# Paired translation matrices, a later load of one weight set, and joined statistics in a spline FFN layer

**Trace summary.** How to read it: one execution, slowest core, us unless ns; L and a number is a source line. 1 busy time by engine, 2 the same in 40 slices (tenths; PEclk the granted TensorE clock), 3 DMA queues, 4 the chain that set the end, 5 groups by cost and what they waited for, 6 DMA issues and landing times. The chain is left out here.

```text
span 1377.1 us, 22266 instructions; the slowest of 8 cores (1357.6 to 1377.1 us)
## 1 busy us (share of the span) xinstructions
PE 1201.6 (87%) x6936; PEld 599.6 (44%) x6936; DVE 648.8 (47%) x1098; ACT 570.1 (41%) x755; POOL 237.3 (17%) x247
## 2 busy tenths in 40 slices
PE   2889999999999999999899989847988885899931
PEld 1444555555555555555555554422333332453411
DVE  2662333333333343333444456763877883333516
ACT  2664333333333333333433333564766763231312
POOL 0001000010000110001200112330433441131422
PEclk9899999999999999999999999978999998899975
DMA  8754843377444684346756768642778849786483
GB/s 193 232 175 77 118 82 67 69 117 127 62 74 75 106 128 72 66 85 96 124 102 109 117 117 292 233 163 54 231 234 286 278 152 278 235 269 224 163 279 150
DMA packets 213150, 210.39 MB, mean 153 GB/s; under 512 B 140944, under 2 KB 175632, under 8 KB 206640
## 3 DMA queue, kind: packets, MB, share of 16 engines
q1 hardware_dynamic: 187024, 153.39, 40.1%
q0 software_dynamic: 26016, 55.59, 21.6%
HBM read 166.46 MB, written 43.25 MB: 152 GB/s over the span
## 5 line engine op out<-in xcount | busy, mean ns | idle before, releaser
L640 PE MATMUL pq<-x2T,wqk 128*128 128x512 bf16 x1536 | 358.5, 379 | 0.0
L1088 DVE TENSOR_REDUCE nmax<-pscore 128x1 f32<-128x256 f32 (+7 forms) x128 | 173.7, 1357 | 199.5 <-PE pscore L933 199.5
L1063 ACT ACTIVATE probs<-pscore,nmax 128x256 bf16<-128x256 f32 (+7 forms) x128 | 156.2, 1220 | 210.6 <-DVE nmax L1088 204.6
L640 PE MATMUL pq<-wvsb,x2T 128*128 128x512 bf16 x1024 | 242.5, 385 | 1.1 <-DVE x2T L701 1.1
L640 PEld LDWEIGHTS pq<-x2T,wqk 128*128 128x128 bf16 x1536 | 146.5, 98 | 148.2
L640 PEld LDWEIGHTS pq<-wvsb,x2T 128*128 128x128 bf16 x1024 | 99.3, 99 | 108.6 <-issue 7.7
L1111 DVE RECIPROCAL rsum<-pout 128x1 f32<-128x1 f32 x128 | 21.6, 169 | 202.6 <-PE pout L988 202.5
L607 POOL DMA_DIRECT2D wqk<-wqk x56 | 29.6, 529 | 493.0 <-PE pscore L933 360.9
L2074 DVE TENSOR_TENSOR gact<-gsil,pu 128x512 bf16<-128x512 bf16 x136 | 91.4, 683 | 26.4 <-ACT gsil L1940 11.1
L652 ACT ACTIVATE kT<-pq,bqkvsb 128x512 bf16<-128x512 f32 x64 | 44.0, 687 | 132.4 <-PE pq L640 132.4
L1625 POOL DMA_INDIRECT act_d<-gact,idxsb x68 | 69.9, 1027 | 139.2 <-DVE gact L2074 138.6
(11 more groups left out here) (163 smaller groups left out, 1463.3 us busy)
## 6 DMA issues: line engine op xcount, KB each, us to landing
xt<-x_row SPq DMA_DIRECT2D x16, 1024.0 KB, 6.4
act<-act_d SPq DMA_DIRECT2D x16, 1024.0 KB, 9.3
wqk<-wqk POOLq DMA_DIRECT2D x56, 256.0 KB, 4.5
xtD<-x_row SPq DMA_DIRECT2D x8, 1024.0 KB, 10.3
xmid<-xtD SPq DMA_DIRECT2D x8, 1024.0 KB, 7.8
gtp<-g_tp SPq DMA_DIRECT2D x34, 240.0 KB, 4.8
wvsb<-wv POOLq DMA_DIRECT2D x24, 256.0 KB, 6.2
dlr<-d_lr SPq DMA_DIRECT2D x8, 768.0 KB, 8.1
```

The lines of the kernel that those rows point to most:

```text
L640: mm = t.matmul(pq[bank(n)][:, :], lhs, rhs, start=(hc == 0), stop=(hc == 15))
L1063: s.activation(P[n % 2][:, 0:w], ps[:, 0:w], AF.Exp, bias=nm[:, n % 2:n % 2 + 1], scale=1.0).then_inc(p_ev, 1)
L1088: v.tensor_reduce(nm[:, n % 2:n % 2 + 1], ps[:, 0:w], op=ALU.max, axis=AX.X, negate=True).then_inc(mx_ev, 1)
```

**Starting point.**

| what | value |
|---|---|
| median of 3 runs (range) | 1378.85 us (1378.66 to 1379.63) |
| the profiled execution | 1378.69 us, span 1377.1 us on core 5 |
| spans of the 8 cores | 1357.6 to 1377.1 us |
| PE, DVE, ACT, POOL busy | 87%, 47%, 41%, 17% |
| last projection matmul starts (L1224) | 909.3 us |
| first instruction behind the projection (L2039) | 932.69 us |
| first cell sums of pass 0 (L1777) | 1183.8 us |
| last group of turns at the end begins (L1852, half 0) | 1343.07 us |
| probsT transposes by DMA in attention (L865), to landing | 2.3 / 3.5 / 8.6 us (min / median / max) |
| half set of residual rows by POOL (L1654), mean | 2.441 us for 1024 columns |
| final stores out<-xz, to landing | 3.8 us for 1024 KB |
| translation matrices dtr, 16 loads, to landing | 2.7 / 5.5 / 11.8 us |

**Computes.**

```python
x = x + _layernorm(_L0_attn_ref(_layernorm(x), w_qkv, b_qkv, w_out, b_out))
x = x + _layernorm(_L0_ffn_ref(_layernorm(x), gate_cp, up_cp, down_cp))
# x is (4, 2048, 2048) f32, 16 heads, causal attention
# FFN: gate_w, up_w (8192, 2048) and down_w (2048, 8192) are cubic (Catmull-Rom)
# interpolations of about 130,000 control points each;
# down_w @ (silu(gate_w @ x) * (up_w @ x))
```

**Patch.** The projection's transposes leave PE and ACT: the SP queue issues one transposing DMA for each tile of xn, straight into xy, and the block ends when all have landed. The translation matrices of two groups lie in one array of up to 17 matrices and are loaded together, four loads in a pass. The down set of group 4 is issued behind all eight act blocks of pass 0, no longer between the fifth and the sixth. In pass 1 PE turns each group's output rows while they are in SBUF (turn_rows), DVE takes their statistics, and mean and deviation of the last four tiles no longer come from the y loaded back. At the end ACT adds the shift to the residual, one DVE instruction multiplies y by the scale and adds it (six of eight half tiles; two go by ACT and POOL), and the last four tiles are stored in eight halves. A few lines of bookkeeping are left out here.

```diff
         n0, steps = best
-        trans.append([[(s, i) for i, (t, s, _) in enumerate(steps) if t == half] for half in range(2)])
-        tr[g, :, :128 * len(steps)] = np.concatenate([m for _, _, m in steps], axis=1)
+        base = sum(len(h) for h in trans[g - 1]) if g % 2 else 0
+        trans.append([[(s, base + i) for i, (t, s, _) in enumerate(steps) if t == half] for half in range(2)])
+        tr[g // 2, :, 128 * base:128 * (base + len(steps))] = np.concatenate([m for _, _, m in steps], axis=1)
...
                         ).then_inc(yp_ld[to % 2], 16)
+        def turn(to):
+            y.wait_ge(norm_b, to + 1 if to < 7 else 9)
+            y.dma_start_transpose(out=AP(xy, to * 128, [[16 * TPC, 128], [TPC, 16], [1, 128]]),
+                                  in_=xn[to % 2][:, :]).then_inc(f_turn[to % 2], 16)
...
                         in_=xt[to % 3][:, :]).then_inc(dx_st[to % 3], 16)
-            if 1 <= to and to + 2 < 8:
-                y.wait_ge(norm_b, to)
-                load(to + 2)
+            if to >= 1:
+                turn(to - 1)
+                if to + 2 < 8:
+                    load(to + 2)
+        turn(7)
+        for i in range(2):
+            y.wait_ge(f_turn[i], 16 * 4)
...
     def _(t):
-        def transposes(to):
-            t.wait_ge(norm_b, to + 1)
-            for hc in range(16):
-                if to == 7 and hc == 8:
-                    t.wait_ge(norm_b, 9)
-                if hc % 8 == 0 and to >= 1:
-                    t.wait_ge(tr_ev, 2 * (to - 1) + hc // 8 + 1)
-                mm = t.matmul(ptr[hc // 8][:, (hc % 8) * 128:(hc % 8) * 128 + 128],
-                              xn[to % 2][:, hc * 128:hc * 128 + 128], ident[:, :],
-                              is_transpose=True, start=(hc % 8 == 0), stop=(hc % 8 == 7))
-                if hc % 8 == 7:
-                    mm.then_inc(tr_mm, 1)
...
                 mm.then_inc(o_mm, 1)
-                if to >= 2 and q == 3:
-                    transposes(to - 2)
-        transposes(6)
-        transposes(7)
...
     def _(s):
-        def store_features(to):
-            for g in range(2):
-                s.wait_ge(tr_mm, 2 * to + g + 1)
-                s.copy(AP(xy, (g * 8) * TPC + to * 128, [[16 * TPC, 128], [TPC, 8], [1, 128]]),
-                       ptr[g][:, :]).then_inc(tr_ev, 1)
...
             if to >= 2:
-                s.wait_ge(tr_mm, 2 * (to - 1))
+                s.wait_ge(f_turn[to % 2], 16 * (to // 2))
...
                              bias=m[:, 4:5], scale=m[:, 3:4]).then_inc(norm_a, 1)
-            if to >= 2:
-                store_features(to - 2)
...
                 second(to - 1, 14 * to)
-        store_features(6)
         second(7, 105)
-        store_features(7)
...
 pt = banks(*[(f"ptF{i}", 1024, BF16) for i in range(8)])
+LAST = [(to, half) for half in range(2) for to in range(4, 8)]
+BY_POOL = (1, 6)
...
         def down_trans(s):
             if s >= 2:
-                y.wait_ge(z_mm, UNIT[("dsc", (s - 2) // 8, 2 * ((s - 2) % 8) + 1)] + 1)
-            y.dma_start(out=dtr[s % 2][:, 0:NTR * 128], in_=d_tr_d[s % 8, :, :]).then_inc(dr_ld[s % 2], 16)
+                y.wait_ge(z_mm, UNIT[("dsc", (s - 2) // 4, 4 * ((s - 2) % 4) + 3)] + 1)
+            y.dma_start(out=dtr[s % 2][:, 0:NTR * 128], in_=d_tr_d[s % 4, :, :]).then_inc(dr_ld[s % 2], 16)
...
             y.wait_ge(f_hi, to + 1)
-            src = (xf0, xf1)[to % 2] if to < 4 else xzone[to - 4]
-            y.dma_start(out=out_d[to * 128:to * 128 + 128, :], in_=src[:, :]
-                        ).then_inc(f_st[to % 2] if to < 4 else o_st, 16)
+            y.dma_start(out=out_d[to * 128:to * 128 + 128, :], in_=(xf0, xf1)[to % 2][:, :]
+                        ).then_inc(f_st[to % 2], 16)
+        def store_half(n):
+            to, half = LAST[n]
+            if n in BY_POOL:
+                y.wait_ge(f_hi, 4 + BY_POOL.index(n) + 1)
+            else:
+                y.wait_ge(f_lo, 4 + n + 1 - sum(m < n for m in BY_POOL))
+            y.dma_start(out=out_d[to * 128:to * 128 + 128, half * 1024:half * 1024 + 1024],
+                        in_=xzone[to - 4][:, half * 1024:half * 1024 + 1024]).then_inc(o_st, 16)
...
             zone_rows(0, z)
-            if z in (1, 4):
-                down_set(3 + (1, 4).index(z))
+            if z == 1:
+                down_set(3)
+        down_set(4)
...
         for g in range(NDG):
-            down_trans(g + 2)
...
             zone_rows(1, g)
+            if g % 2 == 1:
+                down_trans(g // 2 + 2)
...
         for g in range(NDG):
-            if 2 <= g + 2 < NDG:
-                down_trans(8 + g + 2)
+            if g in (2, 4):
+                down_trans(5 + g // 2)
...
+        def turn_rows(g):
+            n = UNIT[("yst", 1, g)]
+            before_unit(("yst", 1, g))
+            t.wait_ge(ya_ev, 8 + g + 1)
+            t.wait_ge(yv_ev, 8 + g + 1)
+            for i in range(8):
+                mm = t.matmul(pt[4 + n % 2][:, i * 128:i * 128 + 128],
+                              yb[(2 * g + i % 2) % 4][:, i // 2 * 128:i // 2 * 128 + 128],
+                              ident[:, :], is_transpose=True, start=(i == 0), stop=(i == 7))
+            mm.then_inc(z_mm, 1)
...
                 cell_sums(tg, g, 1)
+                if tg == 1 and g >= 1:
+                    turn_rows(g - 1)
...
                     down_weights(HOSTED[g], 5)
+        turn_rows(NDG - 1)
         t.wait_ge(f_norm, 4)
-        t.wait_ge(ya_ev, 16)
-        t.wait_ge(yv_ev, 16)
+        copied(t, UNIT[("yst", 1, NDG - 1)])
...
                 s.wait_ge(f_hi, to)
-            dst = yf0 if to < 4 else xzone[to]
             for half in range(2):
-                mm = s.activation(dst[:, half * 1024:half * 1024 + 1024], turned(to)[half][:, :],
+                mm = s.activation(yf0[:, half * 1024:half * 1024 + 1024], turned(to)[half][:, :],
...
             mm.then_inc(f_norm, 1)
+        def shift(to):
+            m = mvf[slot(to)]
+            s.wait_ge(f_shift, to + 1)
+            s.wait_ge(f_ld[to - 2], 16)
+            s.activation(xzone[to - 4][:, :], xzone[to - 4][:, :], AF.Identity, bias=m[:, 4:5],
+                         scale=1.0).then_inc(f_norm, 1)
+        def scaled(n):
+            to, half = LAST[n]
+            s.wait_ge(t_mm, 16 + 2 * n + 2)
+            s.activation(xzone[to][:, half * 1024:half * 1024 + 1024], turned(to)[half][:, :],
+                         AF.Identity, bias=0.0, scale=mvf[slot(to)][:, 3:4]).then_inc(f_norm, 1)
...
             deviation(to)
-            normal(to)
+        for to in range(4, 8):
+            shift(to)
+        for n in BY_POOL:
+            scaled(n)
...
         def add_low(to):
-            x, yy = ((xf0, xf1)[to % 2], yf0) if to < 4 else (xzone[to - 4], xzone[to])
+            x = (xf0, xf1)[to % 2]
             v.wait_ge(f_norm, to + 1)
-            v.wait_ge(f_ld[to % 2 if to < 4 else to - 2], 16 * (to // 2 + 1) if to < 4 else 16)
-            v.tensor_add(x[:, 0:1024], x[:, 0:1024], yy[:, 0:1024]).then_inc(f_lo, 1)
+            v.wait_ge(f_ld[to % 2], 16 * (to // 2 + 1))
+            v.tensor_add(x[:, 0:1024], x[:, 0:1024], yf0[:, 0:1024]).then_inc(f_lo, 1)
+        def row_statistics(g):
+            n = UNIT[("yst", 1, g)]
+            v.wait_ge(z_mm, n + 1)
+            for b in range(4):
+                mm = v.bn_stats(sty[:, 48 * b + 6 * g:48 * b + 6 * g + 6],
+                                pt[4 + n % 2][:, 256 * b:256 * b + 256])
+            mm.then_inc(zv_ev, 1)
+        def last_sum(n):
+            to, half = LAST[n]
+            x = xzone[to - 4]
+            v.wait_ge(f_norm, 4 + to - 4 + 1)
+            v.wait_ge(t_mm, 16 + 2 * n + 2)
+            v.scalar_tensor_tensor(x[:, half * 1024:half * 1024 + 1024], turned(to)[half][:, :],
+                                   mvf[slot(to)][:, 3:4], x[:, half * 1024:half * 1024 + 1024],
+                                   ALU.mult, ALU.add).then_inc(f_lo, 1)
...
                 cell_sums(tg, g)
+                if tg == 1 and g >= 1:
+                    row_statistics(g - 1)
...
                     add_low((2, 3, 5, 6).index(g))
-        for half in range(2):
-            for to in range(4, 8):
-                v.wait_ge(t_mm, 16 + 8 * half + 2 * (to - 4) + 2)
-                for part in (2 * half, 2 * half + 1):
-                    v.bn_stats(stf[slot(to)][:, 6 * part:6 * part + 6],
-                               turned(to)[half][:, part % 2 * 512:part % 2 * 512 + 512]
-                               ).then_inc(f_bn, 1)
-                if half == 1:
-                    v.wait_ge(f_bn, 16 + 8 + 2 * (to - 4) + 2)
-                    v.bn_aggr(mvf[slot(to)][:, 0:2], stf[slot(to)][:, :]).then_inc(f_agg, 1)
-                    if to >= 5:
-                        invert(to - 1)
-                    if to >= 6:
-                        add_low(to - 2)
-        invert(7)
-        add_low(6)
-        add_low(7)
+        row_statistics(NDG - 1)
```

(60 more changed lines are left out.)

**Effect.** Change in run time: -1.5%.

The kernel became faster: the ratio of times to the kernel before is 0.9848 (95% interval 0.9822 to 0.9875), from runs of 1354.76, 1358.3 and 1359.57 us against 1378.76 us (median of 4). The plain median of the changed kernel, 1426.51 us, contains two runs in which the cores of one die ran at a clearly lower granted clock, and all ratios and experiments here leave such runs out. The profiled execution took 1354.76 us.

A forecast was written before the change was run, and what follows sets the result against it. The prediction counted mainly PE's waits and the stretch behind the last group. Its terms -6 -5 -5 +3.5 -16 summed to -28.5 us, so 1350 us, with 1340 to 1364 us in 8 of 10 cases.

The forecast's parts named there:

- The end: From the first last turn of y to the end: 18 us in place of 34, -16 us.
- The projection: Projection tiles: transposes by DMA shorten six tiles, 8 us counted; the last transpose lands late; net -6 us.
- The set of group 4 behind the act blocks: Start of pass 0: PE waits 14.0 us for act; moving the set behind three act blocks gives -5 us.
- The wait for the matrices: Last translation matrices, waited for 7.3 us: loaded before the delaying stores and residual loads; another wait may show, -5 us.
- Turning the rows in pass 1: Pass 1: turning rows adds seven times about 0.5 us to PE, +3.5 us.
- The feared case: Projection: DMA transposes queue, 8.6 us or more each; tiles stretch 11.5 to 17 us, +44 us, near 1394; slower 0.03.

**Why the prediction was right, and where it was not.**

The main cause: the stretch from the last turns of y to the end went from 34.0 to 17.8 us on the slowest core. Of those 16 us the early statistics give 5.5 (with them, but the old normalizing, adding and storing, the stretch takes 28.0 to 28.8 us on the eight cores), and the new form of the sums gives 10 (with whole-tile stores in place of half stores it takes 18.3 to 18.6 us, so the half stores give under 1). The new sums need the early statistics, so the split holds in this order alone, and the parts of the new form (the shift added ahead, one instruction that scales and adds, two adds on POOL in place of four) were not taken apart. The statistics are paid for in pass 1, where PE turns each group's rows: the cell sums of both passes span 140.0 to 141.0 us, and 129.9 to 130.9 with statistics and finish put back. Where the old kernel had a wait of 6.2 to 8.3 us for the translation matrices, on four cores, that price is nearly hidden.

Forecast were 1350 us, in 1340 to 1364, and faster; measured were 1354.76 to 1359.57 us. Point by point:

- The end, forecast as 18 in place of 34 us: it took 17.8. The sum let the stores begin after 2.5 us and gave four MB 12 to 15 us and 3 us behind them. The half stores do begin after 2.5 us. But four whole stores, which begin only after 6.6 us, end after 18.4: they move 378 GB/s in the last 10.4 us, against 313 in the last 9.8 with half stores. So the early start that the sum counted on is worth 0.6 us, and that 18 was met so closely is in part luck.
- The projection, forecast as -6 us net (-8 for the tiles, +2 for the last transpose landing late): -5.1 us between the slowest cores, and 106.3 to 108.3 us with the transposes back on PE and ACT, against 101.2 to 103.7. Up to the end of the last normalizing the stage became 7.3 us shorter, and from there to the first instruction behind the block 2.8 us became 5.0. Both sizes were near, but the path was another. The forecast put the gain on PE's transposes and their stall. PE starts its last long matmul 12.5 us sooner after the first, and that is not what the tiles were waiting for: behind the first tile DVE waited for PE 1.8 us before and 0.8 after. DVE waited 15.1 us for ACT's square roots, which stood behind ACT's copies of the transposes, and 7.6 without these copies: -7.5 us, the gain. Transposes and copies were not moved one without the other.
- The set of group 4 behind the act blocks, forecast as -5 us: with the set put back between them (and whole stores, which act far behind) the stretch of the act blocks takes 34.5 to 37.8 us, against 28.8 to 33.1, some 4 us. DMA's busy share there is 0.91 with the set put back and 1.00 without. Between the slowest cores before and after it is -7.6 us: 4.3 of waiting, and 3.3 of PE's own time, at a granted clock of 0.84 in place of 0.74.
- The wait for the matrices, forecast as -5 of 7.3 us because another wait might show: it vanished whole.
- Turning the rows in pass 1, forecast as seven times 0.5 us, +3.5: this is the step that failed. It counted PE's own time and left out what the turn waits for and what it puts off. It cost 10 us. Moving the turn alone, to the middle of the combination, gained nothing: PE's wait for ACT's copies fell from 6.3 to 0.4 us, that for ACT's normalizing rose from 1.3 to 4.8 us, and PE's busy time grew by 2.5 us on the slowest core, with a mean granted clock of 0.98 in place of 1.00 in the lines below. Moving also DVE's statistics behind the reciprocal brought the cell sums to 132.5 us and the kernel to 0.9797 of before (0.9773 to 0.9821), from 0.9848. In that order the turn costs 2.4 us, and the forecast's term would have been about right.
- The feared case, in which each transposing DMA takes 8.6 us or more and a tile 17 us: the first half came true, with 8.7 us to landing in the median, but a tile took 10.6 us on average. No engine waited for a transpose before the block's end.

The stretch of the cell sums in four kernels, each on one core: statistics and finish put back, the changed kernel, the turn moved alone, the turn moved and the reciprocal first. A line gives start and end, its length, the busy us of PE, PEld, DVE, ACT and POOL (with their instructions), then the granted clock, DMA's share and GB/s:

```profile
1178.30:1308.20 129.90, 126.56 (x673) 61.73 (x674) 56.27 (x93) 43.11 (x72) 41.57 (x35) 1.00 0.67 220
1174.40:1314.50 140.10, 130.33 (x721) 64.16 (x722) 66.03 (x117) 43.44 (x72) 41.50 (x36) 1.00 0.68 226
1179.50:1320.20 140.70, 132.81 (x721) 65.86 (x722) 64.96 (x117) 41.86 (x71) 42.56 (x35) 0.98 0.65 219
1176.70:1309.30 132.60, 129.28 (x722) 64.45 (x723) 66.75 (x117) 43.16 (x72) 41.98 (x36) 1.00 0.67 224
```

PE's idle time (length less busy) is 3.3, 9.8, 7.9 and 3.3 us. So of the 10 us that the changed kernel pays, 6.4 are waits and 3.8 PE's own time. In the last line the waits are back to 3.3 us, and PE is 2.7 us busier than in the first.

How the wait for ACT's copies comes about is seen in pass 1 of the kernel after (timeline: start, us, instruction, idle before):

```profile
1267.17 2.49 DVE L2151 BATCH_NORM_STATS2 stf<-ptF 128x6 f32<-128x512 bf16 x4 [2.86 <-PE ptF L1860]
...
1269.77 0.26 DVE L2154 BATCH_NORM_AGGREGATE mvf<-stf 128x2 f32<-128x24 f32 x1
...
1270.11 1.28 ACT L1996 ACT_TABLE_LOAD   x1 [1.00 <-DVE mvf L2154]
...
1271.40 0.20 ACT L1996 ACTIVATE mvf<-mvf 128x1 f32<-128x1 f32 x1
1271.51 0.57 ACT L1982 CAST xysb<-pz 128x512 bf16<-128x512 f32 x1
...
1272.44 0.61 PE L1871 MATMUL ptF<-identsb,yb 128*128 128x128 bf16 x8 [2.12 <-ACT xysb L1982]
1272.88 3.62 PE L1850 MATMUL pg<-act,dcoef_b 128*128 128x512 bf16 x16
```

The turn shares the two banks of the cell sums, so PE must wait until ACT has copied the first of them (L1982). In ACT's program the square root of a finished tile stands in front of that copy and waits for DVE's statistics; the first of the four also needs a table load of 1.28 us, the only one in this pass. Behind it PE waits 2.1 us, behind the others 0.7 to 1.8. In the kernel before, PE needed that copy only behind the 18 matmuls of the combination, 3.9 us later, so the same delay cost nothing. The Trainium skill, "ScalarE: Activation LUTs", section "What ACT_TABLE_LOAD costs", gives about 1283 ns for the load itself, the same for every set, and this row agrees.

The projection is followed by the cadence of one DVE instruction, the aggregate of a tile. In the kernel after:

```profile
892.78 0.26 DVE L1231 BATCH_NORM_AGGREGATE mvD<-stD 128x2 f32<-128x24 f32 x1
...
903.62 0.26 DVE L1231 BATCH_NORM_AGGREGATE mvD<-stD 128x2 f32<-128x24 f32 x1
```

This tile takes 10.84 us; before, the same aggregate came at 903.56 and 915.11 us, 11.55 apart. Over six tiles the same aggregate takes 63.6 us (850.49 to 914.11) in place of 68.6 (846.53 to 915.11). That is -5.0 us, and DVE's waits for ACT's square roots in that stretch fell by 4.9 (9.7 to 4.8). DVE is busy 53.3 us in both. One such wait in the kernel before:

```profile
871.81 1.91 ACT L1291 COPY xysb<-ptrD 128x1024 bf16<-128x1024 bf16 x2
...
872.19 0.26 DVE L1238 BATCH_NORM_AGGREGATE mvD<-stD 128x2 f32<-128x24 f32 x1
...
873.60 0.21 ACT L1296 ACTIVATE mvD<-mvD 128x1 f32<-128x1 f32 x1
...
873.92 0.16 DVE L1240 RECIPROCAL mvD<-mvD 128x1 f32<-128x1 f32 x1 [1.46 <-ACT mvD L1296]
```

The aggregate ends at 872.45 us, but ACT takes its square root only behind the two copies.

**What to carry to other kernels.**

Before work goes into a pipelined loop, find for each engine what its next instruction waits for, and how much slack each copy had: a small operation placed where a result is first needed can turn hidden delays into waits, and the same operation a few instructions later may cost only its own time. When a move takes one wait away and the time stays, look for the wait that grew, and move its cause too. Work taken off an engine pays by what stood behind it there: ACT's copies went, and DVE, which waited for ACT, gained. At the end of a kernel, where nothing overlaps, shorten the chain per tile: one instruction that scales and adds from PSUM replaced a normalizing pass and an add there.

**What the runs showed of the hardware.**

- Adds of 128x1024 f32 with both inputs in SBUF, on DVE and POOL at once, took 2.683 us on DVE before, and 2.564 on DVE and 3.336 on POOL with the old finish. In these rows the add that began later was the one held up. In pass 1 before, an add of DVE that began 0.04 us before POOL's took 1.23 us and POOL's 3.39; in pass 1 after, one that began 0.55 us behind POOL's took 2.87 us and POOL's 2.35. Apart from each other they took 1.22 and 2.34. The fused sum, which reads y from PSUM, took 1.278 us on DVE while POOL's add took 2.351. The Trainium skill, "SBUF — State Buffer", section "Who interferes with whom", says that a DVE instruction with two SBUF inputs contends with a GpSimd instruction that reads SBUF, and one with at most one such input does not; the rows agree. That the last sums got so much cheaper is part of the 10 us; how much was not measured.
- A transposing DMA of a 128x2048 bf16 tile within SBUF, beside plain 1 MB loads and stores, took 6.3 us of SP's queue and 8.7 us to land (4.4 to 10.0), more than twice attention's 3.5 us for other sizes. It stayed harmless because nothing waited for it before the last tile.
